# SyncE stores the layer-1 mask one tile later, and GpSimd checks the maximum first

**Profile.** The page is one execution under the profiler, slowest core; times in us unless marked ns, Lnnn a source line. Parts: engine busy times, 40 slices in busy tenths (PEclk is TensorE's granted clock), DMA queues, the critical chain, the costliest instruction groups (busy, mean ns, idle before and its releaser), DMA issues.

```text
span 3417.2 us, 110043 instructions
## 1 busy us (share of the span) xinstructions
PE 3239.2 (95%) x35734; PEld 2766.7 (81%) x35734; DVE 2733.3 (80%) x6181; ACT 2708.7 (79%) x3852; POOL 708.6 (21%) x1547
## 2 busy tenths in 40 slices
PE   5769999999999996999999999999999999999999
PEld 4658999999999995887887887887887887887887
DVE  5546777777777774888888888888888888888887
ACT  4436777777777775998998998998998998998997
POOL 1324454555555551000000000000000000000000
PEclk8889999999999998999999999999999999999999
DMA  5558888889798864114114113114114113213211
GB/s 194 162 177 240 265 238 265 259 245 276 229 276 247 257 200 115 59 51 99 52 57 99 52 58 93 56 52 99 58 51 95 55 58 90 60 52 87 69 52 36
DMA packets 506580, 447.27 MB, mean 131 GB/s; under 512 B 52849, under 2 KB 462961, under 8 KB 490097
## 3 DMA queue, kind: packets, MB, share of 16 engines
q1 hardware_dynamic: 506480, 446.25, 45.0%
HBM read 325.72 MB, written 120.32 MB: 131 GB/s over the span
## 4 chain that ended last, share of the span: by engine, by line
PE 58%; issue 3%; DVE 0%; DMA 0%; ACT 0%; SPq 0%; POOL 0%; DVEq 0%; POOLq 0%
PE l_blocks_ L1734 27%; PE l_av_ L1750 15%; PE l_scores_ L1718 14%; PE l_misc_ L1765 2%; PE l_misc_ L1759 0%; DMA l_keys_<-kept_stacks 0%; ACT l_t_ L1810 0%; DVE l_pt_ L1869 0%; POOL l_rstd_ L1696 0%; SPq L1603 0%; DMA l_q_<-kept_stacks 0%; DVE l_t_ L1858 0%; ACT l_pt_ L1815 0%; DVE l_z_ L1891 0%; SPq L1610 0%
## 5 line engine op out<-in xcount | busy, mean ns | idle before, releaser
L1858 DVE CUSTOM_DVE_ANT_0 l_t_<-l_scores_,l_mask_ 128x1024 f32<-128x1024 f32 x1024 | 1221.7, 1213 | 40.5 <-DMA l_mask_<-kept_mask 18.4
L1734 PE MATMUL l_blocks_<-c_ident,l_t_ 128*128 128x128 f32 x8192 | 1177.7, 276 | 36.7 <-DVE l_pt_ L1869 33.1
L1734 PEld LDWEIGHTS l_blocks_<-c_ident,l_t_ 128*128 128x128 f32 x8192 | 923.4, 141 | 299.9 <-ACT l_pt_ L1815 177.5
L1810 ACT ACTIVATE l_t_<-l_t_,l_neg_max_ 128x2048 f32<-128x2048 f32 x512 | 1023.8, 2000 | 24.0 <-DVE l_neg_max_ L1864 24.0
L1815 ACT ACTIVATE l_pt_<-l_blocks_ 128x512 f32<-128x512 f32 x1536 | 855.4, 592 | 233.2 <-PE l_blocks_ L1734 233.0
L1718 PE MATMUL l_scores_<-l_keys_,l_q_ 96*128 96x512 f32 x2048 | 734.7, 440 | 22.7 <-DMA l_keys_<-kept_stacks 20.8
L1750 PE MATMUL l_av_<-l_pt_,l_v_ 128*32 128x128 f32 x16384 | 558.6, 278 | 0.0
L490 PE MATMUL l_av_<-l_xv_,l_pt_ 128*128 128x128 f32 x4096 | 524.8, 277 | 0.0
L1869 DVE COPY l_pt_<-l_blocks_ 128x512 f32<-128x512 f32 x512 | 354.1, 692 | 194.0 <-PE l_blocks_ L1734 192.9
L583 ACT ACTIVATE l_pt_<-l_blocks_ 128x512 f32<-128x512 f32 x512 | 291.9, 596 | 271.3 <-PE l_blocks_ L478 271.3
L490 PEld LDWEIGHTS l_av_<-l_xv_,l_pt_ 128*128 128x128 f32 x4096 | 493.4, 194 | 0.0
(11 more groups left out here) (79 smaller groups left out, 2272.3 us busy)
## 6 DMA issues: line engine op xcount, KB each, us to landing
l_adj_<-adj SPq DMA_DIRECT2D x128, 1024.0 KB, 5.8
l_mask_<-kept_mask SPq DMA_DIRECT2D x128, 512.0 KB, 3.4
kept_stacks<-l_qk_ SPq DMA_DIRECT2D x384, 128.0 KB, 3.1
kept_xt<-l_prep_ SPq DMA_DIRECT2D x127, 256.0 KB, 6.0
l_q_<-kept_stacks SPq DMA_DIRECT2D x1536, 16.0 KB, 1.6
l_keys_<-kept_stacks SPq DMA_DIRECT2D x96, 256.0 KB, 5.3
l_q_<-kept_xt SPq DMA_DIRECT2D x128, 128.0 KB, 2.2
kept_x1v<-l_x1v_ SPq DMA_DIRECT2D x128, 128.0 KB, 3.5
```

What stands on the lines that cost most here:

```text
L1734: last = nc.tensor.transpose(blocks[:, (g % 2) * BANK + k * P:(g % 2) * BANK + (k + 1) * P], t[:, h, m * P:(m + 1) * P], c["ident"][:])
L1810: nc.scalar.activation(t[:, h, :], t[:, h, :], ACT.Exp, bias=neg_max[:, h:h + 1], accum_out=row_sum[p][:, h:h + 1]).then_inc(prob_done, 1)
L1858: nc.vector.tensor_tensor_reduce(out=t[:, h, cols], in0=scores[:, cols], in1=mask[p][:, cols], scale=1.0, scalar=-3.0e38, op0=ALU.add, op1 ...
```

**Old kernel.**

| | before |
|---|---|
| median of 3 runs | 3417.22 us |
| the profiled execution's own time | 3419.12 us |
| its span in the profile | 3417.2 us |
| granted TensorE clock, mean | 0.975 of full speed |
| busy share of the span: TensorE, VectorE, ScalarE, GpSimd | 95%, 80%, 79%, 21% |
| where layer 0 runs | about the first 14.5 of the 40 slices |

**Reference program.**

```python
# layer 0: (adj is 0 or 1 in the inputs, so only a_0 is picked)
def scores(a):
    return leaky_relu(einsum('bnd,bmd->bnm', h * a, h), negative_slope=0.2)
alpha = full(adj.shape, -9e15)
for k, a in enumerate((a_0, a_1, a_2, a_3)):
    alpha = where(adj == k + 1, scores(a), alpha)
x = layernorm(h + einsum('bnm,bmd->bnd', softmax(alpha), h))
# layer 1, 4 heads of 32
mask = where(adj[0] == 0, -1e9, 0.0)
q, k, v = split(x @ in_proj_w.T + in_proj_b, 3)
attn = softmax(einsum('bhnd,bhmd->bhnm', q, k) / sqrt(32) + mask)
out = einsum('bhnm,bhmd->bhnd', attn, v) @ out_w.T + out_b
x = layernorm(x + out)
```

**Modification.** SyncE's step i no longer stores the mask of tile i + 3 but that of tile i + 2, which VectorE made a step before; the stores ahead of the loop stay. GpSimd does `extreme` of tile i + 1 ahead of `split` of step i, where it did `extreme` of tile i behind it, and `split` puts its waits in another order. `extreme` itself now waits for the one before it. TensorE's wait ahead of `turn_x` gets a case of its own for tile 1.

```diff
--- before.py
+++ after.py
@@ -317,8 +317,8 @@
                         load_adj(i + 4, p)
                     if at != 0:
                         store_prep(i + (LEAD - 1), 1 - p)
-                    if at is not None and at < NT - 3:
-                        store_mask1(at + 3)
+                    if at is not None and 1 <= at < NT - 2:
+                        store_mask1(at + 2)
 
                 def graph(b, buf, last=False):
 
@@ -384,13 +384,24 @@
 
             @block.gpsimd
             def _(pool):
+                spares = [pool.alloc_register(f"l0_pool_spare{k}") for k in range(3)]
+
+                def ahead(*values):
+
+                    for spare, value in zip(spares, values):
+                        if not static(value):
+                            pool.reg_mov(spare, pool.to_reg(value))
+                    return [value if static(value) else spare for spare, value in zip(spares, values)]
+
                 def split(j, p):
 
+                    copied, stored, before = ahead(j + 1, (j - p) * 8 + LOTS_IN[p], j)
+                    pool.wait_ge(c["made"], 2)
+                    pool.wait_ge(x_copied, copied)
                     if not (static(j) and j < 2):
-                        pool.wait_ge(prep_stored[p], (j - p) * 8 + LOTS_IN[p])
+                        pool.wait_ge(prep_stored[p], stored)
                     if not (static(j) and j == 0):
-                        pool.wait_ge(prep_done, j)
-                    wait_apart(pool, c, x_copied, j + 1)
+                        pool.wait_ge(prep_done, before)
                     nc.gpsimd.tensor_copy(prep[p][:, 0, :], xf[p][:])
                     nc.gpsimd.tensor_scalar(prep_f[:], xf[p][:], c["a"][:, 0:1], None, ALU.mult).then_inc(prep_f_done, 1)
                     pool.wait_ge(prep_f_done, j + 1)
@@ -406,6 +417,8 @@
 
                 def extreme(i, p):
 
+                    if not (static(i) and i == 0):
+                        pool.wait_ge(high_done, i)
                     pool.wait_ge(neg_max_done, i + 1)
                     nc.gpsimd.tensor_tensor(square[:], neg_max[p][:], neg_max[p][:], ALU.mult).then_inc(squared, 1)
                     pool.wait_ge(squared, i + 1)
@@ -423,22 +436,26 @@
                 def tail_count(i, p):
                     return (i - p) * (TAIL_STORES // 2 * 16)
 
-                def step(i, p, start):
+                def step(i, p, start, end=False):
 
                     if not start:
                         root(i - 1)
+                    if not end:
+                        extreme(i + 1, 1 - p)
                     split(i, p)
-                    extreme(i, p)
                     if not start:
                         split_qk(i - 1, 1 - p, static(i) and i < 3)
 
+                extreme(0, 0)
                 step(0, 0, True)
                 step(1, 1, False)
                 step(2, 0, False)
                 step(3, 1, False)
-                with pool.Fori(2, TILES // 2) as g:
+                with pool.Fori(2, TILES // 2 - 1) as g:
                     for p in range(2):
                         step(g * 2 + p, p, False)
+                step(TILES - 2, 0, False)
+                step(TILES - 1, 1, False, end=True)
                 root(TILES - 1)
                 split_qk(TILES - 1, 1, False)
                 pool.wait_ge(high_done, TILES)
@@ -529,7 +546,9 @@
                     turn(i, p, 1, start)
                     if start:
                         pe.wait_ge(lot_copied, 2 * LOTS)
-                    elif not (static(i) and i < 2):
+                    elif static(i) and i == 1:
+                        pe.wait_ge(x_copied, 1)
+                    else:
                         pe.wait_ge(qk_f_done, 2 * (i - 1))
                         pe.wait_ge(v_done, i - 1)
                     turn_x(p, n)
```

**Effect.** The kernel now needs 2.6% less time.

The changed kernel takes 3327.39 us (median of 4 runs, 3326.05 to 3332.5) against 3416.98 us before (the median of 4 runs by now): 89.6 us less, a ratio of 0.9739 (95% interval 0.9724 to 0.9753). The profiled execution has a span of 3330.6 us, 86.6 us less than before.

What follows compares the result with a forecast made beforehand. The prediction took SyncE's queue order, not a full engine, to bound the first graph; a ceiling of 89 us less 6 us left 83 us of gain, so 3334 us, range 3317 to 3358 us.

Steps and rivals of the forecast that it cites:

- The cause: First graph: no engine is full; SyncE's queue order sets the pace, thirteen waits costing TensorE 64.9 us.
- x_in more than half a tile earlier: First graph: with the store one tile later, the load of x_in goes out over half a tile sooner.
- The feared new wait: First graph, way to no gain: adj's load holds ScalarE back, 64.9 us return, about 3417 us; within 0.2% had chance 0.03.
- The clock: First graph: TensorE, kept busy, should get its full granted clock, 1.00 instead of 0.80.
- The sum: First graph's thirteen slow tiles: 89 us less 6 us leaves a gain of 83 us.
- a ceiling of 89 us: First graph: roughly 200 us of thirteen slow tiles, about 844 matmul records, would take 111 us at the later graphs' pace.
- 6 us for the mask, the transfers and the clock's climb: First graph: estimated deduction for VectorE's mask work, 0.5 MB per tile of added transfers and TensorE's clock rising.
- let the waits for `x_in` nearly vanish: First graph: TensorE's 64.9 us of waits for x_in should nearly disappear.
- The mask beside VectorE's share: First graph: the mask adds VectorE 1.30 us per tile, which fits beside its 77% share.
- GpSimd's move counts for nothing: GpSimd's new order brings no gain, since TensorE is busy all of the time in the later graphs.

**Why the prediction was right in its main point, and which steps missed.**

**The cause.** The prediction was that the order of SyncE's queue, not an engine, sets the pace of the first graph. That holds, and it is the main cause of the gain: SyncE waited for VectorE's last work of a step, the layer-1 mask, before it issued the loads of the next step, so TensorE stood idle until `x_in` had landed. With the full change but that wait put back, and nothing stored behind it, the kernel took 3401.75 us instead of 3327.39; with the later store alone it took 3337.77 against about 3416 before. The Trainium skill, on its page "DMA: Bandwidth & Descriptors", section "Anatomy of one DMA — SWDGE (gpsimd) path", says that a wait for a semaphore happens on the sequencer that issues, before dispatch, and that the DMA engines just consume their queues. The traces agree for SyncE's queue here: before, `x_in` is issued 1.77 us behind the end of the mask in one tile (75.97, then 77.74), after, 1.78 us ahead of its start in another (121.95, then 123.73).

**x_in more than half a tile earlier.** The prediction had the load of `x_in` go out that much sooner. Set against the mask it moved 4.85 us in these two tiles (3.07 us behind the mask's start, then 1.78 us ahead of it): just over half of the new tile of 9.08 us, three tenths of the old one of 16.29. It now goes out 4.44 us before TensorE turns it, and its median time to land is 4.4 us (2.6 before), so it is enough in most tiles and leaves little room. In the first 260 us TensorE's wait for it went from 64.9 us to 10.6, VectorE's for the tail's stores from 29.2 to 0.5.

**The feared new wait.** The prediction named the load of `adj` as the way to lose the gain, since it keeps its wait for the mask and could hold up ScalarE. It does keep it (mask done at 124.95, load at 125.02), but behind `x_in` it has a whole tile to land, and no wait of ScalarE for it shows between 100 and 250 us.

**The clock.** The prediction counted on TensorE's full clock once it stays busy. In windows of 50 us from 50 to 200 us the granted clock was 0.80 to 0.85 before and is 0.94 to 0.98 after. With the idle time of the old kernel merely filled with 24 useless transposes in twelve tiles, the clock of the window from 100 to 150 us was 1.00 instead of 0.85 and the kernel 14.9 us faster, with the order of its queue unchanged. The levels are 1.2 and 2.4 GHz; a share of 0.80 in a window is a mean over both. The Trainium skill, on its page "TensorE: Matmul & The Clock Gate", section "HAM oscillation — how this bites in real kernels", tells of a matmul kernel in which the wait for a DMA throttles TensorE again in every step. The trace of before agrees: its 13 waits for `x_in` are 5.0 us on average (64.9 / 13), and the granted clock falls to its lower level around each.

**The sum, right in size by luck.** The forecast of 83 us was a ceiling of 89 us, for about 200 us of slow tiles at the later pace, less 6 us. Both terms were too small, and the errors nearly cancel. The slow stretch was longer: 211.7 us for thirteen tiles. At the later pace of 8.99 us they would take 116.9 us, so the ceiling of these tiles was 94.8 us. The loss against the later pace was larger too: they take 129.0 us, 12.1 us more and not 6. That makes 82.7 us; 3.9 us more were gained outside these tiles.

**The term that failed: 6 us for the mask, the transfers and the clock's climb.** The prediction let the waits for `x_in` nearly vanish and put the clock's climb into the 6 us. Nearly all of the 12.1 us are these two. TensorE still waits for `x_in` in five tiles, 5.9 us in all, and the granted clock is 0.80 in the first tile and 0.92 in the last four, which is worth about 5.8 us (0.20 of 11.5 us and 0.08 of 43.8, an estimate). The last four tiles alone lose 7.8 us (43.8 less 36.0): there the loads of the next graph stand in the queue ahead of `x_in` and the transfers fill 0.96 of the time. In a second run of the same kernel, in which the clock stayed full, these four took 41.4 us, and TensorE's waits for `x_in`, 5.4 us, are all of what they took beyond 36.0.

**The mask beside VectorE's share.** The prediction added the 1.30 us of the mask to a share of 77% and called it a fit. It did fit, by less than the share says, since busy time leaves out the short gaps between instructions. In the five tiles in the middle of the thirteen (90.89 to 136.77 us) VectorE is busy 41.18 of 45.88 us, and 2.3 us are marked as idle, all of it in waits for TensorE's scores; the other 2.4 us are such gaps. That is 0.5 us of marked idle time a tile, against 1.6 in the later graphs (16.2 us in the ten tiles from 600 to 690 us). These tiles take 9.18 us instead of 8.99, 0.9 us in all, and 0.5 of that is a wait for `x_in`; whether the mask costs the other 0.4 is not shown.

**The other step that failed: GpSimd's move counts for nothing.** The prediction argued this from the later graphs, where TensorE is always busy, and there it does bring nothing (8.99 us per tile before and after). With the store where it was, GpSimd's move brings nothing in the first graph either: 3415.52 us against 3415.72. But once the store is late, the wait counts: in the five middle tiles VectorE waits 6.0 us for GpSimd's sum, which stands behind the split of a later tile, and without that wait they are 2.6 us shorter. With the late store alone such a tile took 9.70 us and the kernel 3337.77 us; with both, 9.18 us and 3327.39, or 3329.84 in a later series. Leaving the sum out instead of moving it gave 9.36 us and 3332.18 us in that series. So about 6 to 12 us of the gain need both parts, each kernel set against the one before in its own series.

Not tried apart is why `x_in` still comes late in the last slow tiles. SyncE's queue waits there too, once 3.3 us for the mask and once 5.6 us until the store of a split tile has landed, and the transfers are nearly full; which of these counts stays open.

**What to carry to other kernels.**

In one in-order queue that issues everything, a store that waits for the step's last work sets the start of the next step's loads, and the idle time that this makes can lower TensorE's clock on top, as it did here (0.80 to 0.85). Store what the step before made, and ask of each wait in the queue what stands behind it. When the main wait goes, look again at the waits that cost nothing beside it: VectorE's for GpSimd's sum was worth 0.5 us in each middle tile (9.70 less 9.18) only once the store was late.

**What the runs showed of the hardware that was not expected.**

Useless work made the kernel faster: 24 transposes in each of twelve tiles, 2.78 us a tile, took 14.9 us off; TensorE's clock from 100 to 150 us was 1.00 instead of 0.85.

With the engines that move them fuller, the stores took longer to land. From 60 to 180 us after the change they move 286 GB/s at 91.5% of the engines' time, where they moved 167 GB/s at 54.3% from 60 to 240 us before. The store of a mask lands in 7.4 us instead of 2.7 and a store of q and k in 6.2 instead of 2.5, but the 1 MB load of `adj` in 6.1 instead of 5.9. Of these only the store of q and k held up an engine in that time, VectorE, once and for 0.5 us.
